# Expert tiles of 384 slots in place of 512 in a two-block mixture-of-experts kernel

### What is the reference?

```python
def _L0_ffn_ref(x, router_w, w1, v1, w2, bias):          # F = 352
    scores = jax.nn.softmax(xt @ router_w, axis=-1)
    expert_weights, expert_idx = jax.lax.top_k(scores, TOP_K)
    h = jax.nn.gelu(jnp.einsum('td,edf->tef', xt, w1), approximate=False) * jnp.einsum('td,edf->tef', xt, v1)
    y = jnp.einsum('tef,efd->ted', h, w2)
...
def _expert_ffn(xf, Wi_e, bi_e, Wg_e, bg_e, Wo_e, bo_e, g_e, b_e):   # second block, F = 512
    h = jax.nn.gelu(xf @ Wi_e + bi_e, approximate=False) * jax.nn.sigmoid(xf @ Wg_e + bg_e)
    r = xf + (h @ Wo_e + bo_e)
    mu = jnp.mean(r, axis=-1, keepdims=True)
    var = jnp.mean(jnp.square(r - mu), axis=-1, keepdims=True)
    return (r - mu) * jax.lax.rsqrt(var + EPS) * g_e + b_e
...
xn = _layernorm(x, axis=-1)
s = _L0_attn_ref(xn, ...)
x = x + s * _silu(_L0_ffn_ref(xn, ...))
xn = _layernorm(x, axis=-1)
s = _L1_attn_ref(xn, ...)
x = x + s * _silu(_L1_ffn_ref(xn, ...))
```

### What does the change do?

The tile becomes 384 slots, three row blocks of 128, and 29 tiles are run in each mixture in place of 23. All widths, loop counts over row blocks, and semaphore counts follow. The number of tiles of each expert is counted against 11 thresholds in place of 8. The order of loads, the weight bytes loaded for each tile and the buffering stay.

```diff
--- before.py
+++ after.py
@@ -37,8 +37,10 @@
 GROUPS = 4
-TILE = 512
-TILES = 23
+TILE = 384
+TILES = 29
+KT = TILE // P
+FULL = -(-SEQS * SEQ // TILE)
 CHOICES = 2 * TOK_TILES
...
@@ -93,7 +95,7 @@
-        thr = sb("thr", [P, EXPERTS])
+        thr = sb("thr", [P, FULL])
...
@@ -158,13 +161,13 @@
-        ids = sb("ids", [P, TILES, 4], U32)
-        ids_now = sb("ids_now", [P, 2, 4], U32)
+        ids = sb("ids", [P, TILES, KT], U32)
+        ids_now = sb("ids_now", [P, 2, KT], U32)
...
-        estats = sb("estats", [P, 4, 6])
-        eagg = sb("eagg", [P, 5, 4])
-        emean = sb("emean", [P, 4])
-        everstd = sb("everstd", [P, 2, 4])
+        estats = sb("estats", [P, KT, 6])
+        eagg = sb("eagg", [P, 5, KT])
+        emean = sb("emean", [P, KT])
+        everstd = sb("everstd", [P, 2, KT])
...
@@ -220,13 +223,13 @@
-        xg = take(2, 4, DX)
-        xb = take(2, 4, D)
+        xg = take(2, KT, DX)
+        xb = take(2, KT, D)
...
-        ysb = take(2, 4, D)
-        res = take(2, 4, D)
+        ysb = take(2, KT, D)
+        res = take(2, KT, D)
...
@@ -560,7 +563,7 @@
                 for r in range(2):
-                    sp.wait_ge(y_stored[L][r], 64 * ((TILES + 1 - r) // 2))
+                    sp.wait_ge(y_stored[L][r], 16 * KT * ((TILES + 1 - r) // 2))
                 for b in range(SEQS):
...
@@ -746,12 +749,12 @@
                     pool.tensor_tensor(xb[:, r, :, :], xg[:, r, :, 0:D],
-                                       spread(bo_row[:, r, :], 1, [P, 4, D]), ALU.add).then_inc(xb_set, 1)
+                                       spread(bo_row[:, r, :], 1, [P, KT, D]), ALU.add).then_inc(xb_set, 1)
...
                     pool.wait_ge(evar_set, i + 1)
-                    pool.tensor_tensor(everstd[:, r, :], everstd[:, r, :], half[:, 0:4], ALU.pow
+                    pool.tensor_tensor(everstd[:, r, :], everstd[:, r, :], half[:, 0:KT], ALU.pow
                                        ).then_inc(erstd_set, 1)
...
@@ -759,11 +762,11 @@
                     if not (isinstance(i, int) and i < 2):
-                        pool.wait_ge(y_stored[L][r], (i - r) * 32)
+                        pool.wait_ge(y_stored[L][r], (i - r) * (8 * KT))
                     pool.tensor_copy(ids_now[:, r, :], ids[:, i, :] if isinstance(i, int) else
...
-                def scatter(i, r, part=range(4)):
+                def scatter(i, r, part=range(KT)):
...
@@ -800,7 +803,7 @@
                     if rows:
-                        scatter(i - 2, r, range(2, 4))
+                        scatter(i - 2, r, range(2, KT))
...
@@ -1022,7 +1025,7 @@
                         pe.wait_ge(glo_set[L], i)
-                    for q in range(4):
+                    for q in range(KT):
                         mm = pe.transpose(ps[:, 0, q * P:(q + 1) * P], xg[:, r, q, 0:D], ident[:, :])
...
@@ -1037,7 +1040,7 @@
                         c = slice(col + at, col + at + M)
-                        split3(pe, ps[0:M, bank + 2 * par, :], wu[:, r, 0, c], wu[:, r, 1, c],
+                        split3(pe, ps[0:M, bank + 2 * par, 0:TILE], wu[:, r, 0, c], wu[:, r, 1, c],
                                gT_hi[:, r, :], gT_lo[:, r, :]).then_inc(done[L], 1)
...
@@ -1049,9 +1052,9 @@
                             pe.wait_ge(y_read[L], i - 1)
-                    for q in range(4):
+                    for q in range(KT):
                         mm = pe.matmul(ps[:, 5 + r, q * P:(q + 1) * P], hT[0:M, par, q * P:(q + 1) * P],
-                                       wdn[0:M, r, f, :], start=(f == 0 and q == 0), stop=(f == last and q == 3),
+                                       wdn[0:M, r, f, :], start=(f == 0 and q == 0), stop=(f == last and q == KT - 1),
                                        skip_group_check=True)
...
@@ -1236,12 +1239,12 @@
                         if L == 0:
-                            act.activation(gact[0:M, par, :], ps[0:M, 1 + 2 * par, :], ACT.Gelu).then_inc(act_set[L], 1)
+                            act.activation(gact[0:M, par, :], ps[0:M, 1 + 2 * par, 0:TILE], ACT.Gelu).then_inc(act_set[L], 1)
                         else:
-                            act.activation(gact[:, par, :], ps[:, 1 + 2 * par, :], ACT.Gelu,
+                            act.activation(gact[:, par, :], ps[:, 1 + 2 * par, 0:TILE], ACT.Gelu,
                                            bias=ebcol[:, r, f:f + 1])
                             act.wait_ge(up_mm[L], n + 1)
-                            act.activation(gsig[:, par, :], ps[:, 2 + 2 * par, :], ACT.Tanh, scale=0.5,
+                            act.activation(gsig[:, par, :], ps[:, 2 + 2 * par, 0:TILE], ACT.Tanh, scale=0.5,
                                            bias=ebcol[:, r, 4 + f:5 + f]).then_inc(act_set[L], 1)
...
@@ -1445,8 +1448,9 @@
                 link(dve.tensor_copy(off[:, :], ps[:, 4, 0:EXPERTS]))
-                link(dve.tensor_tensor(cmp8[:, :, :], spread(off[:, :], 2, E3), spread(thr[:, :], 1, E3), ALU.is_gt))
-                link(dve.tensor_reduce(ntile[:, :], cmp8[:, :, :], AX, ALU.add))
+                O3 = [P, EXPERTS, FULL]
+                link(dve.tensor_tensor(over[:, :, :], spread(off[:, :], 2, O3), spread(thr[:, :], 1, O3), ALU.is_gt))
+                link(dve.tensor_reduce(ntile[:, :], over[:, :, :], AX, ALU.add))
                 link(dve.tensor_tensor(cmp8[:, :, :], before8[:, :, :], spread(ntile[:, :], 1, E3), ALU.mult))
...
@@ -1510,6 +1514,7 @@
                 nch = len(CH[L])
+                CHAIN = KT + 6
...
@@ -1525,34 +1530,34 @@
-                    dve.scalar_tensor_tensor(res[:, r, :, :].rearrange("p q d -> p (q d)"), ps[:, 5 + r, :], 0.5,
+                    dve.scalar_tensor_tensor(res[:, r, :, :].rearrange("p q d -> p (q d)"), ps[:, 5 + r, 0:TILE], 0.5,
                                              xb[:, r, :, :].rearrange("p q d -> p (q d)"), ALU.mult, ALU.add
...
                     dve.wait_ge(y_read[L], i + 1)
-                    for q in range(4):
+                    for q in range(KT):
                         dve.bn_stats(estats[:, q, :], res[:, r, q, :]).then_inc(est_chain, 1)
...
                     even, odd = estats[:, :, 0:3], estats[:, :, 3:6]
-                    dve.wait_ge(est_chain, i * 10 + 4)
+                    dve.wait_ge(est_chain, i * CHAIN + KT)
                     dve.tensor_tensor(eagg[:, 0, :], even[:, :, 1], odd[:, :, 1], ALU.add).then_inc(est_chain, 1)
...
                     dve.tensor_tensor(eagg[:, 2, :], even[:, :, 2], odd[:, :, 2], ALU.add).then_inc(est_chain, 1)
-                    dve.wait_ge(est_chain, i * 10 + 7)
+                    dve.wait_ge(est_chain, i * CHAIN + KT + 3)
                     dve.tensor_scalar(emean[:, :], eagg[:, 0, :], 0.5, None, ALU.mult).then_inc(est_chain, 1)
...
                                       ).then_inc(est_chain, 1)
-                    dve.wait_ge(est_chain, i * 10 + 10)
+                    dve.wait_ge(est_chain, i * CHAIN + KT + 6)
                     dve.scalar_tensor_tensor(everstd[:, r, :], eagg[:, 3, :], 0.25, eagg[:, 4, :],
...
                     dve.wait_ge(vec_in[r], (k + 1) * 32)
-                    dve.wait_ge(est_chain, i * 10 + 10)
-                    for q in range(4):
+                    dve.wait_ge(est_chain, i * CHAIN + KT + 6)
+                    for q in range(KT):
                         ins = dve.scalar_tensor_tensor(y[:, q, :], y[:, q, :], emean[:, q:q + 1], vecs[:, r, 0, :],
...
@@ -1562,8 +1567,8 @@
                     if not (isinstance(i, int) and i < 2):
-                        dve.wait_ge(y_stored[L][r], (i - r) * 32)
-                    for q in range(4):
+                        dve.wait_ge(y_stored[L][r], (i - r) * (8 * KT))
+                    for q in range(KT):
                         ins = dve.scalar_tensor_tensor(ysb[:, r, q, :], y[:, q, :], everstd[:, r, q:q + 1], vecs[:, r, 1, :],
...
```

More of the change, by code:

```diff
@@ L145, in build @@
         cmp8 = sb("cmp8", [P, EXPERTS, EXPERTS])
+        over = sb("over", [P, EXPERTS, FULL])
         ntile = sb("ntile", [P, EXPERTS])
@@ L630, in _ @@
                       allow_small_or_imprecise_dtypes=True).then_inc(pool_con, 1)
-            pool.iota(thr[:, :], [[TILE, EXPERTS]], base=0, channel_multiplier=0,
+            pool.iota(thr[:, :], [[TILE, FULL]], base=0, channel_multiplier=0,
                       allow_small_or_imprecise_dtypes=True).then_inc(pool_con, 1)
@@ L1219, in high_rows @@
                     act.wait_ge(gT_mm[L], i + 1)
-                    act.activation(gT_hi[:, r, :], ps[:, 0, :], copy_f).then_inc(ghi_set[L], 1)
+                    act.activation(gT_hi[:, r, :], ps[:, 0, 0:TILE], copy_f).then_inc(ghi_set[L], 1)
                 def write_y(i, r, k):
@@ L1225, in write_y @@
                     act.wait_ge(ids_now_set[L], i + 1)
-                    act.activation(ysb[:, r, :, :].rearrange("p q d -> p (q d)"), ps[:, 5 + r, :], copy_f
+                    act.activation(ysb[:, r, :, :].rearrange("p q d -> p (q d)"), ps[:, 5 + r, 0:TILE], copy_f
```

(4 more changed lines are left out.)

### Where does the old version spend its time?

The page is one execution under the profiler, slowest core; times in us unless marked ns, Lnnn a source line. Parts: engine busy times, 40 slices in busy tenths (PEclk is TensorE's granted clock), DMA queues, the critical chain, the costliest instruction groups (busy, mean ns, idle before and its releaser), DMA issues.

```text
span 1218.3 us, 20909 instructions
## 1 busy us (share of the span) xinstructions
PE 997.6 (82%) x5560; PEld 637.0 (52%) x5560; DVE 868.6 (71%) x1836; ACT 609.0 (50%) x1174; POOL 584.4 (48%) x627
## 2 busy tenths in 40 slices
PE   4579999999999999979999902568896999999920
PEld 4432343333334344358888802435553888888820
DVE  8576798876789799333333339759984799999945
ACT  1115688765678688824333333113332666666614
POOL 6014677778100000005555545158884377777754
PEclk9999999976799799979999955579997999999975
DMA  8633426777421211036666441022213567777626
GB/s 302 220 138 108 130 85 207 220 237 237 141 83 47 83 34 46 2 124 189 189 205 198 156 123 35 1 60 71 66 57 127 180 203 201 203 208 211 199 76 164
DMA packets 121994, 169.58 MB, mean 139 GB/s; under 512 B 18673, under 2 KB 82514, under 8 KB 118738
## 3 DMA queue, kind: packets, MB, share of 16 engines
q1 hardware_dynamic: 105554, 127.20, 35.1%
q0 software_dynamic: 16384, 41.77, 10.3%
HBM read 106.57 MB, written 63.60 MB: 140 GB/s over the span
## 4 chain that ended last, share of the span: by engine, by line
PE 62%; DVE 11%; issue 7%; DMA 6%; ACT 5%; POOL 5%; SPq 3%; ACTq 0%; DVEq 0%; POOLq 0%
PE ps L1008 10%; PE ps L1053 10%; PE ps L922 10%; PE ps L314 6%; PE ps L316 6%; PE ps L315 6%; PE ps L928 4%; POOL slots_x L737 3%; ACT stage L1187 2%; DMA stage<-in_L_ffn_bo 2%; PE ps L1026 2%; PE ps L960 2%; DMA stage<-q_halves 1%; DVE stage L1639 1%; DVE xn L1400 1%
## 5 line engine op out<-in xcount | busy, mean ns | idle before, releaser
L1483 DVE TENSOR_REDUCE nmax<-ps 128x1 f32<-128x512 f32 x512 | 324.2, 681 | 57.9 <-PE ps L928 57.0
L1187 ACT ACTIVATE stage<-ps 128x512 f32<-128x512 f32 x512 | 273.9, 594 | 93.8 <-PE ps L922 87.6
L773 POOL DMA_INDIRECT token_y<-stage,ids_now x184 | 190.4, 1035 | 133.0 <-ACT stage L1226 66.0
L928 PE MATMUL ps<-stage,stage 32*128 32x512 f32 x512 | 202.9, 560 | 10.6 <-DVE nmax L1483 5.7
L922 PE MATMUL ps<-stage,stage 32*128 32x512 f32 x512 | 188.1, 535 | 24.5 <-ACT stage L1187 18.0
L922 PEld LDWEIGHTS ps<-stage,stage 32*128 32x128 f32 x512 | 75.9, 201 | 194.9 <-ACT stage L1187 164.6
L1053 PEld LDWEIGHTS ps<-stage,stage 128*128 128x128 f32 (+1 forms) x1288 | 165.2, 191 | 13.7 <-DVE stage L1583 1.5
L1053 PE MATMUL ps<-stage,stage 128*128 128x128 f32 (+1 forms) x1288 | 171.1, 276 | 1.0 <-DVE stage L1583 0.9
L1008 PE MATMUL ps<-stage,stage 128*32 128x512 f32 x1024 | 158.5, 696 | 0.7 <-ACT stage L1187 0.7
L737 POOL DMA_INDIRECT slots_x<-xn,pos x128 | 134.6, 1051 | 37.2 <-issue 35.0
L314 PE MATMUL ps<-stage,stage 128*128 128x512 f32 x322 | 142.0, 441 | 3.2 <-ACT stage L1220 3.2
(11 more groups left out here) (202 smaller groups left out, 1623.0 us busy)
## 6 DMA issues: line engine op xcount, KB each, us to landing
stage<-halves_w SPq DMA_DIRECT2D x23, 1024.0 KB, 7.3
stage<-halves_w SPq DMA_DIRECT2D x23, 704.0 KB, 4.5
stage<-slots_x SPq DMA_DIRECT2D x46, 258.0 KB, 3.0
stage<-q_halves SPq DMA_DIRECT2D x32, 256.0 KB
halves_w<-stage POOLq DMA_DIRECT2D x16, 512.0 KB, 3.7
stage<-token_y SPq DMA_DIRECT2D x32, 256.0 KB, 3.8
k_halves<-stage SPq DMA_DIRECT2D x24, 256.0 KB
q_halves<-stage SPq DMA_DIRECT2D x24, 256.0 KB
```

The lines of the kernel that those rows point to most:

```text
L773: pool.indirect_dma_start(out=token_y, out_offset=bass.IndirectOffsetOnAxis(ap=ids_now[:, r, q:q + 1], axis=0), in_=ysb[:, r, q, :], in_of ...
L928: pe.matmul(ps[:, (0, 1, 7)[bank_of(i)], :], head_rows(Qs, g2, j2)[:, t * P:(t + 1) * P], head_rows(Ks, g2, j2), start=True, stop=True).th ...
L1187: act.activation(probs[:, t % 2, j, :], ps[:, 2 + bank_of(i), :], ACT.Exp, scale=SCALE).then_inc(exp_set, 1)
L1483: dve.tensor_reduce(nmax[:, g % 2, at:at + 1], ps[:, (0, 1, 7)[bank_of(i)], :], AX, ALU.max, negate=True).then_inc(max_set, 1)
```

### What were the times without the change?

| | |
|---|---|
| Time, median of 3 runs | 1207.31 us (1198.24 to 1218.77) |
| Profiled execution: its time, its span | 1220.1 us, 1218.3 us |
| TensorE busy | 997.6 us (82%) |
| VectorE busy | 868.6 us (71%) |
| ScalarE busy | 609.0 us (50%) |
| GpSimd busy | 584.4 us (48%) |
| First mixture, stretch 640 to 680 us: TensorE, VectorE, ScalarE, GpSimd busy; DMA share | 40.0, 15.6, 16.2, 22.4 of 40 us; 0.63 |
| Second mixture, stretch 1040 to 1080 us: the same | 40.0, 37.6, 24.9, 30.2 of 40 us; 0.75 |

### What was expected?

TensorE was taken to set the pace in both mixtures, with loads taking over in the second after the change. Sum: 1207 - 6 + 13 - 3 = 1211 us, put at 1209 for slack, between 1190 and 1229.

### Did it help?

New time over old: 1.025, so slower.

The kernel with 384-slot tiles took 1243.14 us (median of 10 runs, 1231.59 to 1256.72) against 1213.22 us (10 runs, 1198.24 to 1218.77): the ratio is 1.025, 95% interval 1.0197 to 1.0302. It became slower, by 24 to 37 us, and 1243 us lies above the range that was given; whether the loss is more than 2% is not settled, as the interval begins at 1.97%. Medians here are over all executions, while ratios and intervals leave out those more than 1.5% above the fastest of their kernel.

A forecast was written before the change was run, and what follows sets the result against it.

The forecast's parts named there:

- TensorE alone: First mixture: 384-column matmuls save about 0.053 us each, so 5.57 us a tile, a gain of 5 to 6 us.
- the loads take over in the second mixture: Second mixture: in-order queue waits for the normalization, bo lands late; 8.25 us a tile, 239 us, 13 more than now.
- first link: Second mixture, from gamma's issue to the turn: 9.4 us, hardly dependent on the tile's size, put at 9.1.
- The second link: Second mixture, from the turn to the next normalization's end: about 9.6 us, shrinking to 7.4.
- the same term: Second mixture's +13 us: 239 us for 29 tiles against 226 us now, from a tile of 9.84 us.
- the shorter last tiles: End of each mixture: the shorter last tile gives back time, about 3 us in all.
- The 2 us taken off: Whole kernel: slack may partly absorb the stall, so 1209 us in place of 1211.
- The case in which all keeps up: Whole kernel: if the loads do not take over, the time is about 1193 us.
- The rival: Second mixture: the 1 MB weight load also lands late, period 9.1 us, +38, 1236 us; chance of slower 0.16.

### Why the time went up by 30 us where almost no change was forecast

The main cause is a loop over two tiles in the second mixture that hardly shrinks with the tile. One in-order queue issues all loads of this stage. It waits for a tile's normalized rows before it issues gamma and beta (the scale and shift of the normalization), and only behind them come Wo (the down matrix), the bias columns, the slots and bo (the output bias). When bo has landed, the turn may start (the transposes with which TensorE begins a tile), and the work up to the next normalization closes the loop. With gamma and beta sent to a spare buffer, so that nothing waited for the normalized rows while issues and bytes stayed, the 384-slot kernel took 1199.5 us in place of 1243.1, a tile of its second mixture 7.71 us in place of 8.89, and no turn waited for bo.

Point by point:

- That TensorE alone would gain was right. In the first mixture a tile was put at 5.57 us and took 5.50 in its steady part, 5.58 in the mean; 5.0 us came from first to last turn, of 5 to 6 forecast. 384-column matmuls follow each other every 0.17 us in place of 0.23.
- That the loads take over in the second mixture, by the wait for normalized rows and the late bo, was right in kind. TensorE stood idle for 21.9 of 160 us there, against 1.1 before. That is 1.2 us in each of about 18 tiles, or 35 us over 29 tiles, nearly the 36.7 us that the stage lost.
- The size of that loop was the step that failed. Its first link, from gamma's issue to the turn, was put at 9.1 us, slightly less than the 9.4 counted before the change. It measured 9.8 to 10.0 us at the six turns from 1014.79 to 1057.53 us, and 10.5 to 11.1 at ten of the twelve turns after them. The issue part held (4.05 to 4.6 us from gamma to bo). The landing did not: 4.8 us, the median of all bo loads, stood in the sum, but where the turn waited for it bo took 5.5 us, and up to 6.5 later. The trace of the kernel before had this already in the bo for which its turns waited: 5.46 to 5.81 us, one of them

```profile
1027.98 5.46 DMA stage<-in_L_ffn_bo
```

- With the up weights halved the bo that was waited for landed in 3.9 to 4.95 us, so that link depends on the bytes in flight beside it.
- The second link, from the turn to the end of the next normalization, was put at 7.4 us and took 7.3 (1014.79 to 1022.10). That it held was in part luck: 1.2 us of it came from a collision that the forecast did not have (below), and without it the link took 6.1 us. Together the two links made a period of 8.89 us, not 8.25: 18.5 us over 29 tiles.
- The base of the same term was also off. One tile of 9.84 us stood for all 23, 226 us; the mean was 9.64 us, 222 us. That hid another 4.6 us of loss. Term for term, the second mixture was put at +13 us and cost about +36 us.
- That the shorter last tiles give back about 3 us was too little: the stages after the first and after the second mixture became 3 and 7 us shorter. The 2 us taken off because slack might absorb some of the stall had no row behind them, and no run shows such slack. The case in which all keeps up was put at 1193 us, though its own terms, 6, 7 and 3 us off 1207, give 1191.
- The rival, that the 1 MB weight load itself comes too late and the tile takes 9.1 us (1236 us), came near the time by another path: TensorE's listed waits are for bo and for a VectorE product, none for the weights. With them halved the awaited bo landed sooner and the tile took 0.73 us less, so they tell through bo. Bandwidth as the pace-setter of the whole stage falls, since the same bytes for each tile went at 250 GB/s without the wait, against 214 with it. In the 5.5 to 6.55 us in which the awaited bo was landing, though, the engines already moved 214 to 250 GB/s.

Inside the loop sits a second cost, no part of the sum before. GpSimd's addition of bo fell in the same moment as the gated product of the last hidden chunk, which then took 1.7 to 1.8 us in place of 0.56, and TensorE waited 11.6 us in 16 places of a 160 us stretch. Before, that addition had met the normalization (726 ns each against 386 after), which TensorE does not wait for directly. From 980 to 1140 us, with mean ns after the comma, the normalization before, and the product and the normalization after:

```profile
L1567 DVE SCALAR_TENSOR_TENSOR stage<-stage,everstd,stage 128x128 f32<-128x128 f32 x68 | 45.3, 726 | 0.0
L1588 DVE SCALAR_TENSOR_TENSOR stage<-stage,stage 128x384 f32<-128x384 f32 x73 | 59.0, 808 | 13.9 <-ACT stage L1247 12.0 <-PE ps L1056 0.5
L1572 DVE SCALAR_TENSOR_TENSOR stage<-stage,everstd,stage 128x128 f32<-128x128 f32 x54 | 18.1, 386 | 0.0
```

The Trainium skill, SBUF — State Buffer, section Terms, calls the port pair of VectorE and GpSimd "exclusive, held for the full instruction", with the loser blocked. The trace agrees in part: the product's 1.83 us exceeds its usual 0.56 by 1.27, more than the 0.97 us of the addition, and it was the product that lost time although it had started 0.43 us before the addition, which took its usual 0.97. With the addition cut to one column the product was back at 0.56 us and the tile 0.46 us shorter, but the waits for bo remained, 19.8 us in 160.

Three things are open. The stages of the traces account for +21.6 us and removing the wait for -32.8 us in the second mixture, while the medians moved by 30 and 43.7; the profiled execution with 384 slots was the fastest of its kernel, the one with 512 slots slower than all timed ones, and no trace shows the slower ones with 384. Long waits for bo were followed by some 3 us at a granted clock of 0.50, twice in the trace of the 384-slot kernel and three times with the short addition; this can feed the next wait and could make some executions slower than others, but no run isolates it. And whether bo is held up by the 1 MB load issued before it or by the one issued about 1 us behind it was not tried, nor why only every second bo landed late.

### What carries over to other kernels?

Smaller tiles shrink the work of a tile but not its chain of issues and landings. Before cutting a tile, follow one in-order queue through a whole period, and compare its fixed chain, wait by wait, with the new period. Take the landing time of the load that was waited for, from the chain of waits, not the median over all loads. Where a queue serves both early needs (next inputs) and late ones (constants that wait for a buffer to come free), the late one's wait is charged to all loads behind it: with that wait gone 384 slots took 1199.5 us and 512 slots 1211.7, with it 1243.1 and 1213.2 (medians).

### What did the runs show of the hardware?

- After waits of 2.5 to 3.3 us on TensorE its granted clock was 0.50 (1.2 GHz) for some 3 us, in five places of two traces; 384-column matmuls then started every 0.32 us in place of 0.17 to 0.18.
- A 64 KB load of bo took 3.1 to 6.55 us to land where the tile's up weights were 1 MB: 3.1 to 3.8 us for the loads between (165 to 201 GB/s moved meanwhile), 5.5 to 6.55 us for those that the turn waited for (214 to 250 GB/s). With 512 KB of up weights all from 977 us on landed in 3.5 to 4.95 us.
- One GpSimd addition of 0.97 us lengthened the VectorE work that it met by 1.1 to 1.3 us, whichever that was: a product (1.7 to 1.8 us in place of 0.56) or, in the run without the queue's wait, the three pieces of a normalization (2.1 to 2.2 us together in place of 0.87). Which one it met differed between runs, and so did whether TensorE paid for it.
